# Projections in six passes over host-turned weights and x, output weights folded on VectorE, the first sequence fetched in the last pass

## What was changed

The constants phase is gone; its work is spread over the first steps of the projections. The weights, x and the output weights come from the host already turned, so that TensorE no longer turns them, and the two pieces of each weight row block are split directly from what was loaded. The two halves become six passes over all 16 tiles: one of values, one of keys, four of queries, each with two banks per tile. One pipeline runs through all passes, and the weights of the next pass are loaded and split in the first two turns of the current one. x is loaded and split six times instead of twice. PSUM holds four projection banks and four turned banks instead of three and three. The output weights are folded by a reduction on VectorE alone, in the first pass. In the last pass, the cached pages and the new rows of the first sequence are fetched into buffers that the attention phase then uses; its own loads start with the second sequence.

```diff
+PASSES = 2 + HK // 2
-        sp.dma_start(keep["w_rows"][:, n % WBUF, :], io[w].rearrange("(r p) d -> r p d", p=P)[row]).then_inc(keep["w_loaded"][n % WBUF], 16)
+GU = 2 * GT
+GROUPS = TILES // GT
+PU = GROUPS * GU
+WSLOTS = 4
...
+def over_passes(eng, stages, peeled=2, peeled_last=2):
+
+
+    def at(p, turn, step):
+        for stage, lag in stages:
+            unit = step - lag
+            if isinstance(turn, int) and turn * GU + unit < 0:
+                if p:
+                    stage(p - 1, GROUPS, turn * GU + unit)
+            else:
+                stage(p, turn, unit)
+
+    for p in range(PASSES):
+        ahead = GROUPS if p == 0 else peeled + 1 if p == 1 else peeled_last if p == PASSES - 1 else peeled
+        for turn in range(ahead):
+            for step in range(GU):
+                at(p, turn, step)
+        if ahead < GROUPS:
+            with eng.Fori(ahead, GROUPS) as turn:
+                for step in range(GU):
+                    at(p, turn, step)
+    for step in range(max(lag for _, lag in stages)):
+        for stage, lag in stages:
+            if step - lag < 0:
+                stage(PASSES - 1, GROUPS, step - lag)
...
+        w_raw = sb("w_raw", [P, KT, 512])
+        w_hi = sb("w_hi", [P, WSLOTS, KT, 512], F32R)
+        w_lo = sb("w_lo", [P, WSLOTS, KT, 512], F32R)
+        x_raw = sb("x_raw", [P, GT, KT, P])
+        roped = sb("roped", [P, GU, 512])
+        staged = sb("staged", [P, GT, 1024])
+        wo_rows = sb("wo_rows", [P, 2, 2, 512])
...
+        proj = [ps(f"proj{i}", [P, 512]) for i in range(GU)]
+        turned = [ps(f"turned{i}", [P, 512]) for i in range(GU)]
...
+        def chunk_of(p, turn, unit):
+
+            if not isinstance(turn, int) or not 0 <= turn * GU + unit < 2 * KT or p + 1 == PASSES:
+                return None
+            return (p + 1) * 2 * KT + turn * GU + unit
...
+            def load_chunk(chunk):
+
+                wait(sp, w_lo_made, chunk + 1 - KT)
+                sp.dma_start(w_raw[:, chunk % KT, :], io["w_turned"][chunk // KT][:, chunk % KT, :]).then_inc(w_loaded[chunk % KT], 16)
+
+            def load_x(p, turn, unit):
+                if unit % 2:
+                    return
+                g = unit // 2 % GT
+
+                wait(sp, x_lo_made, visits(p, turn, unit) - 1)
+                sp.dma_start(x_raw[:, g, :, :].rearrange("p k t -> p (k t)"),
+                             x_dram[g][:, bass.ds(turn + unit // GU, 1), :].rearrange("p n f -> p (n f)")).then_inc(x_loaded[g], 16)
+                if p == 0 and (turn, unit) == (0, 0):
+                    for chunk in range(2 * KT):
+                        load_chunk(chunk)
...
+            def load_wo(p, turn, unit):
+
+                if p or unit % 2:
+                    return
+                pair = turn * GT + unit // 2
+                wait(sp, wo_summed, 2 * pair - 2)
+                sp.dma_start(wo_rows[:, pair % 2, :, :], io["wo_turned"][:, 2 * pair:2 * pair + 2, :]).then_inc(wo_loaded[pair % 2], 16)
...
+            def store(p, turn, unit):
+                if unit % 2 == 0:
+                    return
+                g, t = unit // 2 % GT, turn + unit // GU
+                if p == 0:
+                    wait(sp, v_kept, units(p, turn, unit) + 1)
+                        sp.dma_start(v_dram[g][s][:, bass.ds(t, 1)].rearrange("t n w i d -> t (n w) i d"),
+                                     staged[s * SEQ:(s + 1) * SEQ, g, :].rearrange("t (w i d) -> t w i d", w=2, d=D)).then_inc(v_stored[g], 16)
+                    return
+                wait(sp, turned_kept, ropes(p, turn, unit) + 1)
+                if p == 1:
+                    dst = k_dram[g][:, bass.ds(t, 1)]
+                else:
+                    dst = q_dram[g][:, bass.ds(t, 1), :, (p - 2) * 2 * P:(p - 1) * 2 * P]
+                sp.dma_start(dst.rearrange("p n b f -> p (n b) f"), staged[:, g, :].rearrange("p (b f) -> p b f", b=BPT)).then_inc(qk_stored[g], 16)
+
+            def load_first_pages(p, turn, unit):
+
+                if p + 1 < PASSES or not isinstance(turn, int) or (turn, unit) != (1, 0):
+                    return
+                sp.reg_load(regs, keep["pages"][0:1, 0:NPP])
+                for j in range(NPP):
+                    page = sp.snap(regs[j], min_val=0, max_val=PAGES - 1)
+                    sp.dma_start(keep["k_seq"][0][:, j].rearrange("p h t -> p (h t)"),
+                                 io["k_turned"][bass.ds(page, 1), :, :].rearrange("a p f -> (a p) f")).then_inc(first_loaded, 16)
+                    sp.dma_start(keep["v_seq"][0][(j % 4) * PSIZE:(j % 4 + 1) * PSIZE, j // 4, :],
+                                 io["v_cache"][bass.ds(page, 1), :, :, :].rearrange("a t h d -> (a t) (h d)")).then_inc(first_loaded, 16)
+
+            def load_first_rows(p, turn, unit):
+
+                if p + 1 < PASSES or not isinstance(turn, int) or turn * GU + unit != 1:
+                    return
+                sp.wait_ge(mask_kept, 16)
+                sp.wait_ge(v_stored[0], GROUPS * BPT * 16)
+                sp.wait_ge(qk_stored[0], ((PASSES - 2) * GROUPS + 1) * 16)
+                sp.dma_start(keep["mask_rows"][0][:, :], dram["mask"][0:1, :].broadcast_to([P, KEYS])).then_inc(first_loaded, 16)
+                sp.dma_start(keep["v_new"][0][:, :], dram["v"][0].rearrange("i t w d -> (i t) (w d)")).then_inc(first_loaded, 16)
+                sp.dma_start(keep["k_seq"][0][:, NPP].rearrange("p h t -> p (h t)"), dram["k"][0, 0]).then_inc(first_loaded, 16)
+                sp.dma_start(keep["q_seq"][0].rearrange("p h f -> p (h f)"), dram["q"][0, 0]).then_inc(first_loaded, 16)
+
...
+                sp.wait_ge(qk_stored[g], (PASSES - 1) * GROUPS * 16)
+            sp.wait_ge(v_stored[1], GROUPS * BPT * 16)
+            sp.wait_ge(first_loaded, (2 * NPP + 4) * 16)
...
+            def project(p, turn, unit):
+                g, side, n, m = unit // 2 % GT, unit % 2, units(p, turn, unit), visits(p, turn, unit)
+                first_tile = isinstance(turn, int) and turn * GT + unit // 2 == 0
+                if first_tile:
+
+                    pe.wait_ge(w_hi_made, (2 * p + side + 1) * KT)
+                    pe.wait_ge(w_lo_made, (2 * p + side + 1) * KT)
+                if side == 0:
+                    wait(pe, x_hi_made, m + 1)
+                    wait(pe, x_lo_made, m + 1)
+
+                if p == 0 or (p == 1 and isinstance(turn, int) and turn * GU + unit < GU):
+                    wait(pe, v_kept, n + 1 - GU)
+                else:
+                    wait(pe, crossed_made, ropes(p, turn, unit) + 1 - GU)
+                slot = (2 * p + side) % WSLOTS
+                passes = [(x_hi, w_lo), (x_lo, w_hi), (x_hi, w_hi)]
+                for i, (xs, ws) in enumerate(passes):
                     for k in range(KT):
+                        ins = nc.tensor.matmul(proj[unit % GU][:, :], xs[:, g, k, :], ws[:, slot, k, :],
+                                               start=(i == 0 and k == 0), stop=(i == 2 and k == KT - 1))
+                ins.then_inc(proj_done, 1)
...
+            def turn_out(p, turn, unit):
+                if p == 0:
+                    return
...
+                pe.wait_ge(normed, n + 1)
+
+                wait(pe, turned_kept, n + 1 - GU)
+                for h in range(REP):
+                    ins = nc.tensor.transpose(turned[unit % GU][:, h * P:(h + 1) * P], roped[:, unit % GU, h * P:(h + 1) * P], ident[:, :])
+                ins.then_inc(turned_done, 1)
+
+            over_passes(pe, [(project, 3), (turn_out, 6)])
...
+            def high_chunk(chunk):
+                act.wait_ge(w_loaded[chunk % KT], (chunk // KT + 1) * 16)
+                nc.scalar.activation(w_hi[:, slot_of(chunk), chunk % KT, :], w_raw[:, chunk % KT, :], ACT.Copy).then_inc(w_hi_made, 1)
+
+            def high_weights(p, turn, unit):
+                chunk = chunk_of(p, turn, unit)
+                if chunk is None:
+                    return
+
+                wait(act, proj_done, p * PU)
+                high_chunk(chunk)
+
+            def high_x(p, turn, unit):
+                if unit % 2:
+                    return
+                g, m = unit // 2 % GT, visits(p, turn, unit)
+                act.wait_ge(x_loaded[g], (p * GROUPS + turn + unit // GU + 1) * 16)
+
+                wait(act, proj_done, 2 * (m - 1))
+                nc.scalar.activation(x_hi[:, g, :, :], x_raw[:, g, :, :], ACT.Copy).then_inc(x_hi_made, 1)
+                if p == 0 and (turn, unit) == (0, 0):
+                    for chunk in range(2 * KT):
+                        high_chunk(chunk)
...
+            def square(p, turn, unit):
+                if p == 0:
+                    return
+                n = ropes(p, turn, unit)
+                act.wait_ge(proj_done, units(p, turn, unit) + 1)
+
+                wait(act, summed, n - 1)
+                nc.scalar.activation(squares[:, unit % 2, :], proj[unit % GU][:, :], ACT.Square).then_inc(squared, 1)
...
```

(143 more changed lines are left out.)

534 lines of the change are left out of this document (168 added, 366 removed).

## What the kernel has to compute

```python
B, S, HID = (64, 32, 512); D, HQ, HK = (128, 32, 8)
q = jnp.einsum('bsd,ed->bse', x, Wq).reshape(bsz, seqlen, HQ, D)
k = jnp.einsum('bsd,ed->bse', x, Wk).reshape(bsz, seqlen, HK, D)
v = jnp.einsum('bsd,ed->bse', x, Wv).reshape(bsz, seqlen, HK, D)
q = _rope(_rmsnorm(q, q_norm_w), pos)
k = _rope(_rmsnorm(k, k_norm_w), pos)
...
scores = jnp.einsum('bqhd,bkhd->bhqk', q, k_all) * SCALE
probs = jax.nn.softmax(jnp.where(valid[:, None, None, :], scores, -1e+30), axis=-1)
o = jnp.einsum('bhqk,bkhd->bqhd', probs, v_all).reshape(bsz, seqlen, HQ * D)
cond = jnp.einsum('bse,de->bsd', o, Wo)
# the layer after it: the 8 rows that meet the same row of `kernel` can be added ahead of the product
w = jnp.broadcast_to(kernel[None, :], (8, 512 * 512 // 8)).astype(jnp.float32).reshape(512, 512)
x = x + cond @ w
```

## Where the time went without the edit

| | before |
|---|---|
| time, median of 3 runs | 2231.11 us (2230.32 to 2233.02) |
| the profiled execution's own time | 2231.58 us |
| its span | 2229.8 us |
| TensorE matmul busy | 2116.4 us (95%) |
| VectorE, ScalarE, GpSimd busy | 1259.7 us (56%), 1150.0 us (52%), 709.8 us (32%) |
| mean DMA rate over the span | 193 GB/s |
| projection matmuls (three groups of 768) | 225.0, 208.1 and 206.9 us busy |

### Profiler output for the unedited kernel

One profiled execution on the slowest core, in us unless ns is written; L12 is line 12 of the kernel. 1 busy time (PEld: TensorE's weight loads), 2 busy tenths in 40 slices (PEclk: granted clock), 3 DMA queues, 4 the chain that ended last, 5 costly groups with the idle time before them and its releaser, 6 DMA issues. The chain is left out here.

```text
span 2229.8 us, 49188 instructions
## 1 busy us (share of the span) xinstructions
PE 2116.4 (95%) x14736; PEld 1846.0 (83%) x14736; DVE 1259.7 (56%) x3940; ACT 1150.0 (52%) x2754; POOL 709.8 (32%) x817
## 2 busy tenths in 40 slices
PE   5999998999994899999999999999999999997997
PEld 4888886888883789889888988988988988896775
DVE  5666665666652655555555555555555555553776
ACT  3433334333332566556656556666665655663443
POOL 0666663666665022211222112221222211211111
PEclk7999999999997899999999999999999999999998
DMA  5233334233335888888888888888888878850110
GB/s 181 81 113 113 113 103 156 81 113 113 113 103 178 287 271 265 252 267 273 256 263 270 256 263 277 257 254 273 266 258 263 274 254 263 275 168 25 48 46 35
DMA packets 310586, 430.34 MB, mean 193 GB/s; under 512 B 30785, under 2 KB 229313, under 8 KB 310530
## 3 DMA queue, kind: packets, MB, share of 16 engines
q1 hardware_dynamic: 273522, 295.41, 42.8%
q0 software_dynamic: 36864, 134.23, 17.8%
q10 hardware_dynamic: 144, 0.01, 0.0%
HBM read 374.87 MB, written 54.67 MB: 193 GB/s over the span
## 5 line engine op out<-in xcount | busy, mean ns | idle before, releaser
L1021 PE MATMUL scores<-k_seq,q_seq 128*128 128x288 f32 (+1 forms) x2048 | 562.8, 397 | 35.8 <-DMA k_seq<-in_k_turned 32.1
L1050 PE MATMUL outs<-probs_t,v_seq 128*128 128x128 f32 x4096 | 543.5, 276 | 0.0
L965 ACT ACTIVATE probs_t<-cached_t 128x512 f32<-128x512 f32 x512 | 305.6, 597 | 410.7 <-PE cached_t L1031 410.6
L1050 PEld LDWEIGHTS outs<-probs_t,v_seq 128*128 128x128 f32 x4096 | 497.4, 192 | 1.3
L1021 PEld LDWEIGHTS scores<-k_seq,q_seq 128*128 128x128 f32 x2048 | 351.9, 192 | 97.6 <-DMA k_seq<-in_k_turned 32.3
L923 DVE RECIPROCAL inverse<-total 128x1 f32<-128x1 f32 x512 | 83.8, 164 | 575.8 <-PE scores L1021 575.2
L957 ACT ACTIVATE probs<-scored,top 128x544 f32<-128x544 f32 x512 | 380.3, 743 | 32.1 <-DVE top L917 31.8
L917 DVE CUSTOM_DVE_ANT_0 scored<-scores,mask_rows 128x544 f32<-128x544 f32 x512 | 361.0, 705 | 23.5 <-PE scores L1021 23.5
L1031 PE MATMUL cached_t<-ident,probs 128*128 128x128 f32 x2048 | 308.6, 273 | 0.0
L889 POOL COPY rows_now<-value_rows 128x4 uint32 (+1 forms) x64 | 12.0, 187 | 925.2 <-PE outs L1050 496.1
L1031 PEld LDWEIGHTS cached_t<-ident,probs 128*128 128x128 f32 x2048 | 255.2, 141 | 52.9 <-issue 2.8
(11 more groups left out here) (178 smaller groups left out, 2369.8 us busy)
## 6 DMA issues: line engine op xcount, KB each, us to landing
k_seq<-in_k_turned SPq DMA_DIRECT2D x1024, 128.0 KB
q_kept<-q_out SPq DMA_DIRECT2D x32, 1024.0 KB, 4.3
q_seq<-q_kept SPq DMA_DIRECT2D x64, 512.0 KB
mask_rows<-mask_rows_kept SPq DMA_DIRECT2D x64, 272.0 KB
w_rows<-in_Wq SPq DMA_DIRECT2D x32, 256.0 KB, 4.3
x_rows<-in_x SPq DMA_DIRECT2D x32, 256.0 KB, 2.9
wo_rows<-in_Wo SPq DMA_DIRECT2D x32, 256.0 KB, 3.1
k_kept<-k_out SPq DMA_DIRECT2D x32, 256.0 KB, 4.7
```

Source lines behind the costliest of these rows:

```text
L965: nc.scalar.activation(probs_t[:, unit % 2, 0:CH, :], cached_t[:, :, :], ACT.Copy).then_inc(cached_kept, 1)
L1021: ins = nc.tensor.matmul(scores[:, low:high].rearrange("p (j t) -> p j t", t=PSIZE), q_seq[:, par, h, :], k_seq[:, par, first:last, h, :], ...
L1050: ins = nc.tensor.matmul(outs[:, i, quad * P:(quad + 1) * P], v_seq[:, par, c, h * D:(h + 1) * D], probs_t[:, unit % 2, c, :], start=(c == ...
```

## On the chip

New time over old: 1.0064, so slower.

The changed kernel took 2246.42 us (median of 4 runs, 2244.85 to 2248.27) beside 2230.72 us for the kernel before on the same chip: a ratio of 1.0064, 95% interval 1.0052 to 1.0076. It is slower, where 2155 us was forecast. The profiled execution's span is 2242.9 us, 13.1 us over the 2229.8 us of before.

What follows compares the result with a forecast made beforehand. TensorE was taken to bound the kernel where the change acts; about 55 us from the projections and 16 us on the way into the attention, 71 us in all, gave about 2158 us. Predicted: 2155 us, range 2125 to 2185 us.

Steps and rivals of the forecast that it cites:

- its price for the first pass: First pass of the projections: its 20 MB of traffic was to cost perhaps 5 us.
- 2.72 us for a bank and 3.20 us for one with its turn: Projections: TensorE sets the pace; 32 value banks at 2.72 us and 160 others at 3.20 us make 599 us.
- the seams: Where passes meet: ScalarE's wait for the last projection of the pass before, some 3 us at each of four.
- The rival that was named: Rotation chain at 3.7 us per bank: 160 banks lose 80 us, ending near 2238 us; slower overall got 0.04.
- The forecast of 2.7 us of GpSimd per bank: Rotated banks: GpSimd's share about 2.7 us each with half the table products gone, below TensorE's 3.20 us.
- The start: Before the first bank: 1 MB of weights and one tile loaded and split, with a slow clock, 18 us.
- the end of the turns that was forecast: End of the projections: turns end near 640 us, against about 696 us before, a gain of about 55 us.
- The gain on the way into the attention: From last turns into attention: 32 us become about 10, some 6 are given back; 16 us in the sum.
- The wait before the first scores: Before the first scores: the 32.07 us wait becomes about 10 us for the last store and change of phase.
- The sum itself: Whole kernel: about 55 + 16 = 71 us saved, that is about 2158 us, with 2155 us then predicted.

## Looking back

### Why the prediction was wrong

The cause of the outcome first. The first pass, which makes the values, runs from its fifth tile on at 9.8 us per tile instead of the 5.4 us that TensorE needs for two banks. Each store of values stands in SyncE's order behind a load of output weights; that load waits for a sum on VectorE, which comes after ScalarE's wait for the store of the tile before. So every tile pays one whole round trip of a store, 5.3 us, and the steps behind it, 4.8 us (10.08 us in the round followed on the timeline), and the second pass begins at 159.4 us. With nothing changed but these loads put behind the stores, it began at 105.5 us and the kernel took 2193.8 us, 52.6 us less; with the stores issued two steps earlier instead, 2189.1 us. Either edit alone turns the change from 0.6% slower into about 2% faster than the kernel before.

The step of the prediction that failed is its price for the first pass: "the first pass's 20 MB of traffic perhaps 5". It asked whether the DMA engines have room, and they have (by the sizes of its loads and stores the pass moves some 23 MB): in the kernel with the loads behind the stores the first pass moves 243 GB/s and TensorE is busy for 78.58 of 80 us. What it did not ask is in which order SyncE issues, and what each wait in that order stands behind. Start and first pass were to end at 110 us and ended at 159.4: 49 us.

The other terms, point by point:

- The prediction had TensorE set the pace where nothing disturbs it, at 2.72 us for a bank and 3.20 us for one with its turn. That was right: between the seams of the changed kernel it is busy for 70.00 of 70 us and the turns stand 3.20 us apart. The rival that was named, that the rotation would hold TensorE back at 3.7 us per bank for want of a value bank in each tile, did not come about there. The forecast of 2.7 us of GpSimd per bank rested on half the table products going; they rose from 128 to 160, and GpSimd took 61.43 us for the 21.9 banks of that stretch, 2.8 us each, which is still under 3.20.
- The start was forecast at 18 us. The first bank starts at 10.21 us and the second at 15.46. Start and traffic together were put at 23 us; with the loads behind the stores the second pass began at 105.5 us, 18.5 us above the 87.0 us of 32 banks. So both terms were ample once the ring was gone.
- The seams, the first turns of a pass in which the weights of the next are split, were put at 3 us each, for ScalarE's wait alone; a whole one cost 10.0 us (a pass takes 112.5 us where 32 banks at 3.20 us are 102.5). With the splits started three steps later, without that wait, a pass took 108.6 us; with the splits at every other step, 105.3 us. The wait was seen, and about of the right size; not seen was that the eight splits in a row fill VectorE, which in the seam is busy for 35.65 of 36.00 us. At four seams of this size it is 28 us more than forecast.
- Not in the sum at all: in the last pass SyncE issues 32 loads of pages in one step, and the x tile of the bank to come waits behind them. TensorE stood for 8.49 us; with two pages per step the kernel took 9.0 us less.
- Together these, 49, 28 and 8.5 us, are the gap between the end of the turns that was forecast, 640 us, and the measured 726.2 us.
- The gain on the way into the attention was forecast at 16 us and came out at 16.3 us, but not by its terms. The wait before the first scores fell by 28.0 us (32.07 to 4.08), where 22 was forecast; of this 11.6 us were given back, where 6 was forecast, since VectorE first waits for the table of pages (10.9 us) and later for a load of the second layer (7.5 us), and TensorE's scores stand behind it. That the sum fits is luck.
- The sum itself has slips: 2231.1 us less 71 us is 2160 us and not 2158, and the forecast of 2155 us lies below both without a reason given.

With the three faults mended together (the loads behind the stores, the splits at every other step, the pages two per step) the kernel took 2155.55 us, close to the 2155 us of the forecast: the large terms of the sum describe a kernel whose transfers are issued in an order that does not chain them. That the two figures fall together to the microsecond is chance. In that kernel the second pass began at 103.4 us where 110 was put down, the rest of the projections took 534.3 us instead of 530, the way into the attention gained 18 us instead of 16, and the kernel before, timed beside it, was itself 2.3 us slower.

### What to carry to other kernels

When a transfer moves into a queue that an engine issues in order, draw the order of its waits: every transfer behind a wait inherits it, and a store behind a load that itself depends on the store before it makes a ring, in which each round pays a full round trip of the store; here two buffers did not break it. The sign of the ring here was a pass in which no engine was near full and the DMA engines were half idle (0.49 busy). Where that is seen, look at the order of issue first, ahead of buffers or bytes. Work that is put "under" a stage is costed on the engine that does it, within the steps where it is done, and spread over as many steps as the stage has.

### What the runs showed of the hardware

Differences of two operands in SBUF on VectorE took up to twice their time when GpSimd worked beside them. The low part of x had taken 0.66 us before, when one operand came from PSUM and GpSimd was at work beside it as well. In the changed kernel both operands lie in SBUF: it took 0.69 us in the first pass, with GpSimd idle (at 61.42 us of its timeline, for one), and over the whole run the median was 1.22 us. In a seam the low part of the weights took 0.69 us at 268.96, with GpSimd idle, and 1.36 us at 271.51, beside GpSimd. GpSimd's scaling rose from a mean of 1044 to 1263 ns. Two engines' timeline in a seam:

```profile
271.04 1.27 POOL L645 TENSOR_TENSOR roped<-straight,crossed 128x512 f32<-128x512 f32 x1 [3.18 <-DVE straight L581]
...
271.51 1.36 DVE L549 TENSOR_TENSOR w_lo<-w_raw,w_hi 128x512 fp32r<-128x512 f32 x1
...
272.27 1.50 POOL L654 TENSOR_TENSOR roped<-roped,rstd 128x512 f32<-128x512 f32 x1
...
272.79 1.52 DVE L562 TENSOR_TENSOR x_lo<-x_raw,x_hi 128x512 fp32r<-128x512 f32 x1
```

Each seems to wait for the other in turn: the low part of the weights starts at 271.51 while GpSimd's sum runs until 272.31, and ends at 272.87, 0.56 us after it; GpSimd's scaling starts at 272.27 and ends at 273.77, 0.90 us after that; the low part of x starts at 272.79 and ends at 274.31, 0.54 us after the scaling. Read so, none is slow, and each record holds the wait for the other. No run here takes GpSimd away in a seam, so the price of this within the 10.0 us of a seam is not measured by itself.

The Trainium skill, page "SBUF — State Buffer", section "Who interferes with whom", says that VectorE and GpSimd share a pair of ports, taken by one instruction at a time, and that a VectorE instruction with two SBUF inputs meets a GpSimd instruction that reads SBUF there. This trace agrees: 0.69 us alone, 1.36 to 1.52 us in the rows above, and each ends a little under one undisturbed length after the other.

TensorE's clock fell with the idle time that the ring made. After 4.92 us of idleness the granted clock was 0.50, that is 1.2 GHz, and the next four products took 2.05 us; after 1.54 us it was 1.00 (2.4 GHz) and they took 1.16 us:

```profile
62.20:67.40 5.20, 5.19 (x12) 4.12 (x13) 3.54 (x4) 0.00 (x0) 0.00 (x0) 0.50 0.31 80
72.20:76.90 4.70, 4.68 (x21) 3.89 (x22) 3.07 (x4) 0.00 (x0) 0.00 (x0) 1.00 0.24 37
```

The length of the last wait does not tell it alone: after 2.22 us, at 111.61, the first four products took 1.28 us and the next four 1.91. Over the stretch from 40 to 150 us the mean clock was 0.84.

In the first pass the lower clock cost nothing, since TensorE is no link of the ring: the round that began with the clock at 0.50 took 10.01 us (62.21 to 72.22) and the next, which began at 1.00, 10.20 us (72.22 to 82.42). In the last pass, where TensorE sets the pace, it did cost: after the wait of 8.49 us the next turn came 5.24 us later (633.85 to 639.09) instead of 3.20.
